# Two buffer sets in the first layer norm of an adaLN block, and one slot less in its weight ring

### Which function is being tuned?

```python
x = L0_attn_x                                   # (4, 2048, 2048) float32
mod = (_silu(L0_c) @ L0_wmod).reshape(4, 6, 1, -1)   # wmod is 2048 x 12288
sa, ca, ga, sb, cb, gb = (mod[:, i] for i in range(6))
...
h = _layernorm(x, axis=-1) * (1 + ca) + sa      # mean, variance, eps 1e-5
x = x + ga * attn(h, W_Q, W_K, W_V, W_O)
h = _layernorm(x, axis=-1) * (1 + cb) + sb
x = x + gb * ffn(h, ...)
```

### Which lines change?

The first layer norm gets two copies of `xbf`, `xsq`, `rows_b1`, the row buffers, the row for the broadcast and its PSUM tiles, and a state of its own for each copy; piece s uses copy s % 2. The temporary `t1sb` is gone: VectorE writes its two products in place over the x tile. `p_ma2` is gone, so all halves use one PSUM row, and `ringB` goes from 4 slots to 3. The order in which instructions are emitted is as it was, apart from two small memsets at the start. The second layer norm passes its old buffers. In `emit_ln_piece`, `rowa`, `rowb`, `rowbf` become the arguments `rA`, `rB`, `rbf` everywhere.

```diff
-    xbf = es1.enter_context(nc.sbuf_tensor("xbf", [128, DC * 128], BF16))
-    xsq = es1.enter_context(nc.sbuf_tensor("xsq", [128, DC * 128], BF16))
-    rows_b1 = es1.enter_context(nc.sbuf_tensor("rows_b1", [128, 512], BF16))
-    t1sb = es1.enter_context(nc.sbuf_tensor("t1sb", [128, DC * 128], F32))
-    p_rs = es1.enter_context(nc.psum_tensor("p_rs", [1, 128], F32))
-    p_rq = es1.enter_context(nc.psum_tensor("p_rq", [1, 128], F32))
+    xbf = [es1.enter_context(nc.sbuf_tensor(f"xbf{i}", [128, DC * 128], BF16))
+           for i in range(2)]
...
+    p_rs = [es1.enter_context(nc.psum_tensor(f"p_rs{i}", [1, 128], F32)) for i in range(2)]
+    p_rq = [es1.enter_context(nc.psum_tensor(f"p_rq{i}", [1, 128], F32)) for i in range(2)]
     p_ma = es1.enter_context(nc.psum_tensor("p_ma", [1, 512], F32))
-    p_ma2 = es1.enter_context(nc.psum_tensor("p_ma2", [1, 512], F32))
...
-    ringB = Ring(em, es1, "rB", 4, 2048, BF16)
+    ringB = Ring(em, es1, "rB", 3, 2048, BF16)
...
         for mbh in range(10):
-            emit_mod_half(mbh // 2, mbh % 2,
-                          ringB, (p_ma if mbh % 2 == 0 else p_ma2)[0:1, 0:512],
-                          p_mt[:, :])
+            emit_mod_half(mbh // 2, mbh % 2, ringB, p_ma[0:1, 0:512], p_mt[:, :])
...
-    ln1_state = {"mod_wait": v_ca1 if SUB1 >= 1 else None}
+    ln1_states = [{"mod_wait": v_ca1 if SUB1 >= 1 else None} for _ in range(2)]
...
         slot = s_idx % 2
+        st = ln1_states[slot]
...
-        v_h = emit_ln_piece(xl[slot][:, :], dst, ca1, 0, p_rs[0:1, 0:128],
-                            p_rq[0:1, 0:128], ln1_state, rows_b1, p_bc1[:, :],
-                            t1sb, xbf, xsq)
+        v_h = emit_ln_piece(xl[slot][:, :], dst, ca1, 0, p_rs[slot][0:1, 0:128],
+                            p_rq[slot][0:1, 0:128], st, rows_b1[slot],
+                            p_bc1[slot][:, :], None, xbf[slot], xsq[slot],
+                            rowsA[slot], rowsB[slot], rowbf if slot == 0 else rowbf2)
         x_free[slot] = v_h
         if s_idx < 14 and SUB1 >= 1:
             emit_mod_half((10 + s_idx) // 2, (10 + s_idx) % 2, ringB,
-                          (p_ma if s_idx % 2 == 0 else p_ma2)[0:1, 0:512], p_mt[:, :])
+                          p_ma[0:1, 0:512], p_mt[:, :])
...
# in emit_ln_piece, called with t1b = None
-        t3 = t1b[:, :].rearrange("p (c t) -> p c t", c=DC)
+        tdst = x_src_ap if t1b is None else t1b[:, :]
+        t3 = tdst.rearrange("p (c t) -> p c t", c=DC) if t1b is not None else x3
```

More of the change, by code:

```diff
@@ L330, in emit_bcast, with emit_ln_piece @@
         return s_b
-    def emit_ln_piece(x_src_ap, dst_fn, cvec, svec_col, prow_s, prow_q, state, rows_b, pbc, t1b, xbfb, xsqb):
+    def emit_ln_piece(x_src_ap, dst_fn, cvec, svec_col, prow_s, prow_q, state, rows_b, pbc,
+                      t1b, xbfb, xsqb, rA, rB, rbf):
         LD = state.get("x_ready")
@@ L363, in emit_ln_piece @@
             w_row.append(state["bc_read"])
-        em.op("scalar", lambda s: s.mul(rowa[0:1, 0:128], prow_s, 1.0 / D),
+        em.op("scalar", lambda s: s.mul(rA[0:1, 0:128], prow_s, 1.0 / D),
               waits=w_row, inc=True)
-        em.op("scalar", lambda s: s.mul(rowa[0:1, 128:256], prow_q, 1.0 / D))
+        em.op("scalar", lambda s: s.mul(rA[0:1, 128:256], prow_q, 1.0 / D))
         em.drain("scalar")
-        s_m2 = em.op("scalar", lambda s: s.activation(rowb[0:1, 0:128], rowa[0:1, 0:128],
+        s_m2 = em.op("scalar", lambda s: s.activation(rB[0:1, 0:128], rA[0:1, 0:128],
                                                       AF.Square), inc=True)
         state["rows_read"] = s_m2
-        v_var = em.op("vector", lambda v: v.tensor_sub(rowb[0:1, 128:256], rowa[0:1, 128:256],
-                                                       rowb[0:1, 0:128]),
+        v_var = em.op("vector", lambda v: v.tensor_sub(rB[0:1, 128:256], rA[0:1, 128:256],
+                                                       rB[0:1, 0:128]),
                       waits=[s_m2] + ([state["v_prev"]] if state.get("v_prev") else []),
@@ L375, in emit_ln_piece @@
         em.drain("vector")
-        em.op("vector", lambda v: v.tensor_scalar_add(rowb[0:1, 128:256],
-                                                      rowb[0:1, 128:256], 1e-5), inc=True)
+        em.op("vector", lambda v: v.tensor_scalar_add(rB[0:1, 128:256],
+                                                      rB[0:1, 128:256], 1e-5), inc=True)
         v_vare = em.mark("vector")
-        s_sd = em.op("scalar", lambda s: s.activation(rowb[0:1, 256:384], rowb[0:1, 128:256],
+        s_sd = em.op("scalar", lambda s: s.activation(rB[0:1, 256:384], rB[0:1, 128:256],
                                                       AF.Sqrt),
                      waits=[v_vare], inc=True)
-        v_rs = em.op("vector", lambda v: v.reciprocal(rowa[0:1, 256:384], rowb[0:1, 256:384]),
+        v_rs = em.op("vector", lambda v: v.reciprocal(rA[0:1, 256:384], rB[0:1, 256:384]),
                      waits=[s_sd, state.get("bc_read")], inc=True)
         em.drain("vector")
-        v_bp = em.op("vector", lambda v: v.tensor_mul(rowa[0:1, 128:256], rowa[0:1, 0:128],
-                                                      rowa[0:1, 256:384]),
+        v_bp = em.op("vector", lambda v: v.tensor_mul(rA[0:1, 128:256], rA[0:1, 0:128],
+                                                      rA[0:1, 256:384]),
                      waits=[state.get("bc_read")], inc=True)
@@ L396, in emit_ln_piece @@
             w_bc.append(state["rowbf_free"])
-        s_cv = em.op("scalar", lambda s: s.copy(rowbf[:, :], rowa[0:1, 0:512]),
+        s_cv = em.op("scalar", lambda s: s.copy(rbf[:, :], rA[0:1, 0:512]),
                      waits=w_bc, inc=True)
-        g_bc = emit_bcast(rowbf[:, :], rows_b[:, :], pbc, waits=[s_cv], bf=True)
+        g_bc = emit_bcast(rbf[:, :], rows_b[:, :], pbc, waits=[s_cv], bf=True)
         state["rowbf_free"] = g_bc
@@ L411, in emit_ln_piece @@
         em.drain("vector")
+        t1r = tdst if t1b is None else t1b[:, :]
         w_ts = [state["mod_wait"]] if state.get("mod_wait") else []
@@ L415, in emit_ln_piece @@
                   lambda v, dc=dc: v.tensor_scalar(
-                      dst_fn(dc), t1b[:, dc * 128:(dc + 1) * 128],
+                      dst_fn(dc), t1r[:, dc * 128:(dc + 1) * 128] if t1b is not None
+                      else bass.AP(x_src_ap.tensor, x_src_ap.offset + dc * 128,
+                                   [[DC * 128, 128], [1, 128]]),
                       cvec[:, dc:dc + 1], mod_sb[:, svec_col + dc:svec_col + dc + 1],
@@ L430, in build_nc @@
     xl = [es1.enter_context(nc.sbuf_tensor(f"xl{i}", [128, DC * 128], F32)) for i in range(2)]
-    xbf = es1.enter_context(nc.sbuf_tensor("xbf", [128, DC * 128], BF16))
-    xsq = es1.enter_context(nc.sbuf_tensor("xsq", [128, DC * 128], BF16))
-    rows_b1 = es1.enter_context(nc.sbuf_tensor("rows_b1", [128, 512], BF16))
-    t1sb = es1.enter_context(nc.sbuf_tensor("t1sb", [128, DC * 128], F32))
-    p_rs = es1.enter_context(nc.psum_tensor("p_rs", [1, 128], F32))
-    p_rq = es1.enter_context(nc.psum_tensor("p_rq", [1, 128], F32))
+    xbf = [es1.enter_context(nc.sbuf_tensor(f"xbf{i}", [128, DC * 128], BF16))
+           for i in range(2)]
+    xsq = [es1.enter_context(nc.sbuf_tensor(f"xsq{i}", [128, DC * 128], BF16))
+           for i in range(2)]
+    rows_b1 = [es1.enter_context(nc.sbuf_tensor(f"rows_b1{i}", [128, 512], BF16))
+               for i in range(2)]
+    rowsA = [es1.enter_context(nc.sbuf_tensor(f"rowsA{i}", [1, 512], F32))
+             for i in range(2)]
+    rowsB = [es1.enter_context(nc.sbuf_tensor(f"rowsB{i}", [1, 512], F32))
+             for i in range(2)]
+    p_rs = [es1.enter_context(nc.psum_tensor(f"p_rs{i}", [1, 128], F32)) for i in range(2)]
+    p_rq = [es1.enter_context(nc.psum_tensor(f"p_rq{i}", [1, 128], F32)) for i in range(2)]
     p_ma = es1.enter_context(nc.psum_tensor("p_ma", [1, 512], F32))
-    p_ma2 = es1.enter_context(nc.psum_tensor("p_ma2", [1, 512], F32))
     p_mt = es1.enter_context(nc.psum_tensor("p_mt", [128, 1], F32))
-    p_bc1 = es1.enter_context(nc.psum_tensor("p_bc1", [128, 512], F32))
-    ringB = Ring(em, es1, "rB", 4, 2048, BF16)
+    p_bc1 = [es1.enter_context(nc.psum_tensor(f"p_bc1{i}", [128, 512], F32))
+             for i in range(2)]
+    ringB = Ring(em, es1, "rB", 3, 2048, BF16)
     rowm = es1.enter_context(nc.sbuf_tensor("rowm", [1, 512], F32))
@@ L457, in build_nc @@
     em.drain("vector")
+    em.op("vector", lambda v: v.memset(rowsA[0][0:1, 384:512], 0.0), inc=True)
+    em.drain("vector")
+    em.op("vector", lambda v: v.memset(rowsA[1][0:1, 384:512], 0.0), inc=True)
+    em.drain("vector")
     misc["v_siluc"] = em.op("scalar", lambda s: s.activation(silu_c[:, :], c_f32[:, :],
@@ L481, in build_nc @@
               waits=w_ld, dma_inc=(s_x[slot], 16))
-        ln1_state["x_ready"] = (s_x[slot], x_loads[slot] * 16)
+        st["x_ready"] = (s_x[slot], x_loads[slot] * 16)
```

(3 more changed lines are left out.)

### Where does the old version spend its time?

How to read it: one execution, slowest core, us unless ns; L and a number is a source line. 1 busy time by engine, 2 the same in 40 slices (tenths; PEclk the granted TensorE clock), 3 DMA queues, 4 the chain that set the end, 5 groups by cost and what they waited for, 6 DMA issues and landing times. The chain is left out here.

```text
span 4148.2 us, 46287 instructions; the slowest of 8 cores (4136.0 to 4148.2 us)
## 1 busy us (share of the span) xinstructions
PE 3400.7 (82%) x14394; PEld 1370.7 (33%) x14394; DVE 1119.2 (27%) x2039; ACT 644.8 (16%) x1312; POOL 469.0 (11%) x891
## 2 busy tenths in 40 slices
PE   3544378888888888888886289999999999999997
PEld 0222222222222222222233134444444444444443
DVE  0145522222222222222224512122221221312212
ACT  0233222222222222222212210000000000000000
POOL 1111000000000000000000012122122121211211
PEclk8566577777777777777788589999999999999998
DMA  9877411011101101111122035555545454454544
GB/s 208 149 143 142 91 31 16 16 16 16 21 16 21 16 16 16 18 19 16 16 38 39 1 52 86 74 74 74 74 73 81 68 80 72 72 84 67 76 74 117
DMA packets 128926, 246.51 MB, mean 59 GB/s; under 512 B 15681, under 2 KB 56770, under 8 KB 126402
## 3 DMA queue, kind: packets, MB, share of 16 engines
q0 software_dynamic: 125824, 209.92, 34.1%
q1 hardware_dynamic: 2882, 33.63, 2.4%
HBM read 444.94 MB, written 8.39 MB: 109 GB/s over the span
## 5 line engine op out<-in xcount | busy, mean ns | idle before, releaser
L543 PE MATMUL pacc<-h_full,rA 128*128 128x512 bf16 x2560 | 600.1, 395 | 19.4 <-DMA rA<-wk 19.3
L1241 PE MATMUL pdn<-ysb,rD 128*128 128x512 bf16 x2560 | 569.8, 386 | 13.1 <-DVE ysb L1185 10.0
L1131 PE MATMUL px<-h,rA 128*128 128x512 bf16 x2560 | 568.2, 380 | 0.8 <-ACT comb L329 0.8
L1156 PE MATMUL px<-h,rA 128*128 128x512 bf16 x2560 | 565.6, 379 | 0.0
L543 PEld LDWEIGHTS pacc<-h_full,rA 128*128 128x128 bf16 x2560 | 255.9, 101 | 349.4 <-issue 76.2
L1241 PEld LDWEIGHTS pdn<-ysb,rD 128*128 128x128 bf16 x2560 | 253.6, 99 | 328.1 <-issue 37.5
L1173 DVE TENSOR_TENSOR ysb<-x1s,px 128x1024 bf16<-128x1024 bf16 x80 | 97.6, 1221 | 961.0 <-PE px L1156 961.0
L1131 PEld LDWEIGHTS px<-h,rA 128*128 128x128 bf16 x2560 | 251.0, 98 | 305.2 <-issue 4.9
L1156 PEld LDWEIGHTS px<-h,rA 128*128 128x128 bf16 x2560 | 250.5, 98 | 302.0
L1251 DVE SCALAR_TENSOR_TENSOR x_own<-pdn,gbcl,x_own 128x512 f32<-128x512 f32 x320 | 240.2, 751 | 345.9 <-PE pdn L1241 345.9
L1145 ACT ACTIVATE x1s<-px 128x1024 bf16<-128x1024 f32 x80 | 81.9, 1024 | 1480.8 <-PE px L1131 1480.8
(11 more groups left out here) (150 smaller groups left out, 2368.2 us busy)
## 6 DMA issues: line engine op xcount, KB each, us to landing
rB<-wmodA POOLq DMA_DIRECT2D x96, 512.0 KB, 9.7
rA<-wg POOLq DMA_DIRECT2D x128, 256.0 KB, 5.4
rA<-wu POOLq DMA_DIRECT2D x128, 256.0 KB, 5.6
rD<-wd POOLq DMA_DIRECT2D x256, 128.0 KB, 5.3
xl<-ximg SPq DMA_DIRECT2D x16, 1024.0 KB, 11.9
rA<-wk POOLq DMA_DIRECT2D x32, 256.0 KB, 4.9
rA<-wq POOLq DMA_DIRECT2D x32, 256.0 KB, 4.8
rA<-wv POOLq DMA_DIRECT2D x32, 256.0 KB, 4.7
```

Of the source, the lines that this page charges most:

```text
L543: t.matmul(pacc[:, bank * 512:bank * 512 + 512], ub[:, (dc % 8) * 128:(dc % 8) * 128 + 128], moving_fn(dc, qtr), start=(dc == 0), stop=(dc ...
L1131: lambda t, ub=ub, dc=dc, half=half: t.matmul(px1[:, half * 512:half * 512 + 512], ub[:, (dc % 8) * 128:(dc % 8) * 128 + 128], h2[:, dc * ...
L1156: lambda t, ub=ub, dc=dc, half=half: t.matmul(px3[:, half * 512:half * 512 + 512], ub[:, (dc % 8) * 128:(dc % 8) * 128 + 128], h2[:, dc * ...
L1241: t.matmul(pdn[rot][:, :], ub[:, dloc * 128:dloc * 128 + 128], ysb[:, hc * 1024 + th * 512: hc * 1024 + th * 512 + 512], start=(hc == 0), ...
```

### What were the times without the change?

| what | value |
|---|---|
| measured time, median of 2 runs | 4415.22 us (4352.57 to 4477.88) |
| the profiled execution | 4149.75 us |
| its span, core 5 (cores 4136.0 to 4148.2) | 4148.2 us |
| TensorE matmul, busy | 3400.7 us (82%) |
| VectorE, busy | 1119.2 us (27%) |
| ScalarE, busy | 644.8 us (16%) |
| mean granted TensorE clock, core 5 | 0.833 |
| from 60 to 120 us: TensorE busy, DMA share | 35.40 us, 1.02 |
| from 240 to 300 us: TensorE, VectorE, ScalarE busy | 30.75, 28.11, 17.68 us |
| the same stretch: granted clock, DMA share | 0.65, 0.75 |

### Faster or slower?

The kernel now needs 1.6% more time.

| | before | after |
|---|---|---|
| profiled execution | 4149.75 us | 4222.1 us |
| its span, slowest core | 4148.2 us | 4220.5 us |
| first cast of the first piece, mean of 8 cores | 169.7 us | 184.9 us |
| distance of two pieces, core 5 (mean of 13, between the halves' row copies) | 21.78 us | 26.15 us |
| attention's first matmul, mean of 8 cores | 520.2 us | 594.4 us |

The change made the kernel slower: ratio 1.0162, 95% interval 1.0118 to 1.0207. With the kernel before at about 4150 us that is 67 us. The plain medians (4230.27 us after; 4366.85 us before over ten runs, 4415.22 us over the first two) also hold executions in which the cores of a die ran at a lower clock; the ratio leaves those out.

A forecast was written before the change was run, and what follows sets the result against it. The prediction took a serial chain to set the piece stage's time, with DMA saturated in the first ten halves. It summed 4415 + 55 (late fourth tiles) + 5 (first ten halves) = 4475 us, range 4390 to 4550 us.

The forecast's parts named there:

- The fourth tile came late: Halves behind the pieces: with three slots the chain waits 3.6 to 7.9 us per half; 55 us taken over 14.
- The ten halves ahead of the pieces: First ten halves, DMA saturated: three slots turn in 9.3 us, 3.1 us a tile; 5 us added for forty tiles.
- Two buffer sets and a shared PSUM row: Piece stage: the second set removes waits that program order already satisfies, and one PSUM row costs nothing; 0 us.
- The opposite case: Pieces: a hidden wait on shared rows and buffers is real, 3 us less in each of 16; about 4380 us.

### Why was the prediction right, with one term too small?

**The main cause.** The kernel became slower because the ring that holds the modulation weights went from 4 slots to 3. With that edit alone the kernel before was 1.0177 times as slow (1.0154 to 1.0200); with everything else of the change and 4 slots it was 0.9999 (0.9985 to 1.0012). The change itself measured 1.0162 (1.0118 to 1.0207). The prediction had 60 us more, a little slower and most likely within 2%; about 67 us came. Its absolute figure, 4475 us, stands on the median of 4415 us over two runs, where the profiled execution had 4149.75 us (4222.1 us after); the figure to judge is the difference.

**The fourth tile came late: right.** The prediction said that four slots hold one half exactly, that with three the last tile is issued 2.4 us into the half and wanted at 4.8 us, and that it lands 6.0 us after its issue at best, so that the chain waits 3.6 us or more; it took 55 us over 14 halves, near the low end of its 50 to 110 us, since few other transfers would be under way. On core 5 the trace after shows, averaged over the 14 halves, the issue 2.4 us in, the landing 5.7 us after it, the first twelve matmuls done at 4.95 us and a gap of 3.4 us (2.4 + 5.7 - 4.95 = 3.15 us, and 0.2 us from the landing to the next matmul). The price of a half was larger than the wait: pieces came 26.15 - 21.78 = 4.4 us later each, 61 us in 14. With three slots in this stage alone attention started 59.7 us late. That 55 us came so near is in part luck: the wait alone gives 47 us, a little below the lowest value that the prediction allowed, and a cost that it did not have made up the rest. The Trainium skill, Perfetto Trace Analysis, section Optimization Strategy, says that the same gap repeating on the engine that should be saturated can mean that there is no room for the next tile. By that rule, this trace agrees, with one gap in each of 14 halves behind the pieces, gone with the fourth slot; but TensorE is not saturated here, it is one link of a serial chain (30.75 us busy between 240 and 300 us before).

**What the wait left out: the clock.** The remaining 1 us of the 4.4 us lies in the matmuls themselves: on core 5 the first twelve of a half took 4.75 us before and 4.95 us after on average, the last four 1.15 and 1.66 us, and the 0.2 us by which the twelfth and thirteenth overlap in an unbroken half is gone. Two halves of the kernel before, then parts of three halves of the kernel after, by stretch (window, length, busy time of TensorE, of its weight loads, VectorE, ScalarE and GpSimd with counts; then the granted clock, the DMA share, GB/s):

```profile
252.00:254.00 2.00, 2.00 (x6) 0.61 (x5) 1.91 (x2) 0.00 (x0) 0.75 (x2) 0.50 0.00 0
254.00:256.10 2.10, 2.02 (x7) 0.48 (x5) 2.00 (x5) 0.00 (x0) 0.84 (x2) 0.70 0.78 113
...
273.00:275.00 2.00, 2.00 (x6) 0.54 (x5) 2.00 (x1) 0.00 (x0) 0.50 (x1) 0.50 0.00 0
275.00:277.60 2.60, 2.49 (x10) 0.76 (x8) 2.51 (x2) 0.00 (x0) 0.99 (x3) 0.86 0.64 98
```

```profile
258.00:261.30 3.30, 3.30 (x8) 0.76 (x6) 3.21 (x2) 0.00 (x0) 1.06 (x2) 0.51 0.34 20
261.30:265.40 4.10, 0.03 (x1) 0.00 (x0) 4.00 (x16) 0.00 (x0) 0.53 (x1) 0.91 0.97 158
265.40:267.40 2.00, 1.86 (x4) 0.37 (x4) 0.47 (x2) 0.00 (x0) 0.00 (x0) 0.50 0.99 158
...
345.45:346.50 1.05, 1.01 (x4) 0.28 (x4) 1.05 (x5) 0.00 (x0) 0.00 (x0) 1.00 1.09 218
...
553.25:554.30 1.05, 1.02 (x4) 0.28 (x4) 1.05 (x5) 0.00 (x0) 0.00 (x0) 1.00 0.00 0
```

Before, the clock rose from 1.2 to 2.4 GHz before the matmuls of an unbroken half were done (0.70 and 0.86 on average over the last stretches shown), and in 8 of 14 halves the last four ran in 1.03 us. After, in the half from 256.06 us, the clock rose as the twelve matmuls ended: it stood at 0.91 while TensorE waited, and was back at 0.50 when the last four ran, in 1.86 us. In 8 of the 14 halves the last four ran at 0.50 in 1.86 or 1.87 us. In two others, the rows at 345.45 and 553.25 us, the clock stood at 1.00 behind the gap, and the four took 1.02 us, no more than in an unbroken half. So the 0.5 us that the last four lost on average is the clock, not the stopping and restarting.

**The ten halves ahead of the pieces: the term that was mis-sized.** The prediction called them "just balanced" at 3.1 us a tile and added 5 us for the forty tiles. They cost 14.8 us: with three slots in them alone the kernel measured 1.0039 (1.0013 to 1.0066), 16 us, and the first cast came at 184.5 us instead of 169.7. The step that failed divided 6.9 us of landing and 2.4 us of use by three slots. A tile was issued every 3.6 us instead of 3.1, so a slot's round took 3 x 3.6 = 10.8 us and not 9.3. Over the tiles issued from 60 to 165 us on core 5 the trace tells what a round was made of: 7.8 us to land, 0.8 us until the first matmul reads the tile, 1.7 us of matmuls and 0.5 us until the slot's next issue; before, with four slots, 9.9, 0.7, 1.7 and 0.5 us. So two parts were too small. The larger is the landing: 6.9 us was the fastest of the tiles before, and with three in flight they took 7.8 us, which is 0.9/3 = 0.3 us a tile. The other is the time from landing to the next issue, 3.0 us and not 2.4, which is 0.2 us a tile, because a landed tile waits while TensorE takes none: between two halves it does the copy's wait and four transposes. The start of such a pause in the kernel after, and in the kernel before:

```profile
113.06 0.57 ACT L261 COPY rowm<-p_ma 1x512 f32<-1x512 f32 x1 [10.92 <-PE p_ma L251]
...
116.30 1.86 PE L251 MATMUL p_ma<-rB,silu_c 128*1 128x512 bf16 x4
118.41 1.87 PE L251 MATMUL p_ma<-rB,silu_c 128*1 128x512 bf16 x4 [0.24 <-DMA rB<-wmodA]
118.71 0.53 POOL L100 DMA_DIRECT2D rB<-wmodA  x1 [4.72 <-PE p_ma L251]
```

```profile
106.56 0.57 ACT L261 COPY rowm<-p_ma 1x512 f32<-1x512 f32 x1 [11.79 <-PE p_ma L251]
...
109.80 3.57 PE L251 MATMUL p_ma<-rB,silu_c 128*1 128x512 bf16 x8
...
112.56 0.53 POOL L100 DMA_DIRECT2D rB<-wmodA  x1 [5.07 <-PE p_ma L251]
```

The pause is the same in both, 3.2 us, and the queue on GpSimd stands for 4.7 us after and 5.1 us before; it belongs in the balance, but it is not what the fourth slot changed. What changed is that a tile landed only 2.0 us sooner with one fewer in flight. To keep one tile in 3.1 us with three slots the round had to be 9.3 us, and with 3.0 us spent behind the landing that leaves 6.3 us to land, the fastest of all landings in this stretch. The DMA share from 120 to 180 us fell from 0.99 to 0.91 (161 to 141 GB/s). Half a microsecond in each of some thirty tiles is the 15 us.

**Two buffer sets and a shared PSUM row: right at 0 us.** The prediction said that the sets remove waits which the order of instructions already satisfies, since the next piece's casts stand behind the half's copies on ScalarE whatever they write to, and that one PSUM row costs nothing because the transposes already hold TensorE until it is read. The change without its smaller ring was 0.9999 (0.9985 to 1.0012); this is for its parts together, which were not tried one by one. That order and not a buffer kept the pieces apart was shown by moving it: with a single buffer set and the casts of the next piece emitted ahead of the half, the kernel was 0.9901 (0.9872 to 0.9930), 41 us faster, and pieces came 18.9 us apart. The Trainium skill, PSUM — Partial Sum Buffer, section Engine vs sequencer instructions, calls ScalarE's queue strict FIFO; the traces here agree, with the cast at 270.56 right behind the half's last copy although its buffer had long been free. The opposite case that the prediction feared, a hidden wait on the shared buffers worth 3 us in each of 16 pieces, does not exist; its 4380 us did not follow from its own terms either, since 48 us less than 4475 us is 4427 us, and its earliest landings take off 5 us more.

**Given back later.** Attention started 74.2 us late on the mean of the cores, and the mean span grew by 68.2 us. The delay was still 74.6 us at the first matmul with routed-expert weights, so the 6 us came back behind it. On core 5 it went from 77.3 us to 81.7 us and then to 72.4 us at the end. Why was not tried.

### What carries over to other kernels?

Before a second buffer set is bought, ask whether any instruction could run earlier with it: if the engine's own order holds the instruction back, the set is worth nothing, and moving the instruction may give the overlap without a second buffer. Count what the memory is taken from. If a ring holds exactly one burst of its consumer, the last slot is dear: without it the last tile is asked for only when the burst has begun, and what its landing takes beyond the matmuls still to run shows in full, here 3.4 us in each of 14 bursts, and 4.4 us with the slower matmuls around the gap. And when a ring feeds without pause, work out a slot's whole round: the landing as it will be with the new number in flight, not the fastest one seen, the use, and the time that a landed tile waits while its consumer takes none.

### What was not expected of the hardware?

- With one tile fewer in flight each landed sooner, but not by a quarter, and less was moved: between 60 and 180 us the median from issue to landing fell from 9.6 to 7.8 us with three slots, while the core's rate fell from 161 to 145 and 141 GB/s.
- The granted clock of TensorE can be high while the engine waits and low when it works: 0.91 over a wait of 4.1 us, 0.50 over the four matmuls behind it, which took 1.86 us and not the 1.02 us of the same four at 1.00.
